# An attention and expert kernel on eight cores: one load's place, zero products, and four pieces of work in other places

## The chip, the cores and the metric

One Trainium2 chip with 8 cores. Each core has its own engines: TensorE (PE, matmuls; PEld is its weight load), VectorE (DVE), ScalarE (ACT), GpSimd (POOL) and SyncE (SP, here a DMA issuer), with SBUF and PSUM as memories. All cores run the same program on their own two of the sixteen batches. The metric is the device time of the slowest core in microseconds (us).

## What is computed

The input is 16 x 512 x 128. The reference, cut to its frame:

```python
def attn(x):                                  # B, T=512, C=128; 16 heads of 64
    q, k, v = heads(x @ Wq), heads(x @ Wk), heads(x @ Wv)
    q, k = rmsnorm(q, q_rms_w), rmsnorm(k, k_rms_w)
    omega_eff = softplus(omega) * slopes
    gate = softplus(einsum('bthd,hd->bht', k, u / norm(u)) / sqrt(D))
    bias = -dist * omega_eff[:, None, None] * gate[:, :, None, :]   # dist = i - j, causal
    return merge(softmax(q @ k.T / sqrt(D) + bias) @ v) @ Wproj

x = x + layernorm(attn(layernorm(x)))
x = x + layernorm(moe(layernorm(x)))          # 16 experts, 4 kept, and a shared one
```

## The kernel before

A core handles two batches, t = 0 and t = 1, of 512 tokens each. A prologue loads and normalises batch 0, turns x (`xT`, L1167), projects the first heads (`qk0`, L1038 to L1040: three matmuls for a product that is split into a high and a low part), and makes the gate weights. Two iterations follow, each over eight slots m, one for a pair of heads: the products q k^T (`products`, L1061) in three units with the bias added by small bf16 matmuls (`positions`, L1068), the exponentials on ScalarE (L751), the causal mask on GpSimd, and the outputs P V (`pv`, L1116). Into each slot a table puts other pieces of work: `FIRST_SLOTS` for t = 0 and `SECOND_SLOTS` for t = 1. A tail finishes the second batch.

Pieces have short names: `tq` and `tk` are the turns of a pair's q and k (L1045), `ty` the turn of a pair's output (L1124), `qk0`, `qk1`, `v0`, `v1` are projected chunks (0 and 1: first and second half of the heads; a v chunk is 128 tokens by 512 columns), `gl` the gate logits (L1201), `al` the turn of the bias columns (L1159). `TURNS_AHEAD` says how many pieces of a slot stand ahead of the third unit of the products; the rest stand behind it. Every engine takes the pieces in the order of the same tables. The pieces use four PSUM banks (`ps_work`) in turn, by a piece's place in the table: a piece waits until the one four places before it has been read.

Each engine has one queue in program order, and semaphores tie them together. In the prologue TensorE issues `zero_products`: products of a zeroed tile into a bank that is not read, nine ahead of the turn of x, five behind it, two behind the gate logits. A zero product is two matmul records. `turn_u` (L1017) turns the 16 normalised rows of u, VectorE copies them into columns (`u_columns`, L1481), and `gate_weights` multiplies Wk by them (L1024, eight records of two columns each time). VectorE scales the result (`wg`, L1488), which `gl` needs. `omega_slopes` (L1542, L1544) is two small steps on VectorE. GpSimd makes the reciprocal root for u (`u_rnorm`) ahead of `unit_u` (L1473).

The `consts` load holds the identity that every turn on TensorE uses, with positions, slopes and coefficients: 79 KB. It is the first of four loads on ScalarE's DMA queue (L696); x and the first weights are on SyncE's queue. TensorE waits for `consts` ahead of the turn of x, VectorE in `u_squares`, GpSimd ahead of its copy of the identity.

Of the kernel before, what the change touches and what calls it, by code (L numbers as in the profile page):

```python
# [86 lines left out]
    return [placed(t, p) for p in SLOTS[t][m] if p[0] != "pv"]  # L87


TURNS_AHEAD = {0: (3, 2, 2, 3, 4, 3, 3, 3), 1: (2, 3, 3, 3, 4, 3, 3, 0)}  # L90


def ahead_of_third_unit(t, m):
# [39 lines left out]
def build(nc, x, Wq, Wk, Wv, WkT, Wproj, k_rms_w, omega, u, router_wT, e_bias, gate_up_T, down_T,  # L133
# [22 lines left out]
    at = 0  # L156
# [6 lines left out]
    with ExitStack() as ctx:  # L163
# [31 lines left out]
        const = sb("consts", [P, P + NT + H + 2 * NT + 2])  # L195
# [26 lines left out]
        al = sb("alibi_tok", [P, NT * AL_STEP - GROUP], BF16)  # L222
# [75 lines left out]
        for k, (name, n) in enumerate(LATE.items()):  # L298
            at = 2 * BANK + 32 * k
# [393 lines left out]

        @block.scalar
        def _(act):
            act.dma_start(const[:, :], consts).then_inc(consts_in, 16)  # L696
            for dst, src in [(u_heads[:, :], u), (wk_b[:, :], k_rms_w.partition_broadcast(H))]:
                act.dma_start(dst, src).then_inc(u_in, 16)
            act.dma_start(omega_b[:, :], omega.partition_broadcast(P)).then_inc(omega_in, 16)
            act.preload_act_table_set("natural_log_exp_and_others")  # L700

            def split_w(k, g):
# [301 lines left out]
        def _(pe):  # L1004
            def zero_products(n):

                for _ in range(n):
                    pe.matmul(ps_s[1][1][:, 0:P], yp[0][:, 0, :], yp[0][:, 0, :], start=True, stop=True)

            pe.wait_ge(pool_setup, 2)  # L1010
            zero_products(9)
            pe.wait_ge(consts_in, 16)

            def turn_u():
# [56 lines left out]
            def first_units(t, m):  # L1071

                pe.wait_ge(q_lo_ready, nth(t, 0, PAIRS, m))
                pe.wait_ge(k_lo_ready, nth(t, 0, PAIRS, m))
                products(t, m, 0)
                if t == 0 and m == 0:
                    piece(-1, "al", 0)
                products(t, m, 1)
                if m % 4 == 0:
                    pe.wait_ge(alT_ready, nth(t, 0, 2, m // 4))  # L1080
                if t == 0 and m == 2:
                    pe.wait_ge(rest_alT_ready, 1)
                if t == 0 and m < PAIRS // 2:
                    pe.wait_ge(al_rows_ready, m + 1)
                for k in range(2):
                    for b in range(2):
                        at = b * D + k * GROUP
                        positions(t, m, k, UNITS[k][0], b, slice(at, at + GROUP)).then_inc(scores_ready, 1)
# [153 lines left out]
            def prologue():  # L1242

                for kind, i in PROLOGUE:
                    if kind == "al":
                        continue
                    piece(-1, kind, i)
                    if (kind, i) == ("xT", 0):
                        zero_products(5)
                    if (kind, i) == ("qk0", 1):  # L1250
                        turn_u()
                    if (kind, i) == ("qk0", 3):
                        gate_weights(0)
                    if (kind, i) == ("v0", 0):
                        gate_weights(1)
                    if (kind, i) == ("gl", 0):
                        zero_products(2)

            def iteration(t):

                for m in range(PAIRS):
                    first_units(t, m)
                    for kind, h in pvs(t, m):
                        piece(t, kind, h)
                    for at, kind, i in ahead_of_third_unit(t, m):
                        piece(at, kind, i)
                    third_unit(t, m)
                    for at, kind, i in behind_third_unit(t, m):
                        piece(at, kind, i)

            def tail():

# [136 lines left out]
        def _(dve):  # L1409
# [445 lines left out]
            def prologue():  # L1855

                piece(-1, "xT", 0)
                u_squares()
                split_w("q", 0)
                unit_u()  # L1860
                piece(-1, "qk0", 0)
                u_columns()
                piece(-1, "qk0", 1)
                mean_squares(-1, 1, 0, 0)
                piece(-1, "qk0", 2)
                root_fixed(-1, 1, 0, 0)
                scale_pair(-1, 1, 0, 0)
                piece(-1, "qk0", 3)
                mean_squares(-1, 1, 0, 1)
                omega_slopes()  # L1870
                gate_weights()
                root_fixed(-1, 1, 0, 1)
                scale_pair(-1, 1, 0, 1)
                gate_logits(-1, 1)
                piece(-1, "tk", 0)
                alibi_columns(-1, 1, 0, between=lambda: piece(-1, "tq", 0))
                scale_pair(-1, 1, 1, 1)
                scale_pair(-1, 1, 1, 0)
                piece(-1, "qk0", 4)
                piece(-1, "qk0", 5)  # L1880
# [273 lines left out]
```

## Time and profile before

| | us |
|---|---|
| median of 3 runs | 243.43 (243.2 to 243.44) |
| the profiled execution | 242.86 |
| its span, slowest core (core 6) | 241.1 |
| spans of the eight cores | 237.4 to 241.1 |

| engine, core 6 | busy us | share of the span |
|---|---|---|
| PE | 229.5 | 95% |
| PEld | 194.5 | 81% |
| DVE | 178.0 | 74% |
| ACT | 145.5 | 60% |
| POOL | 59.2 | 25% |

The profile is of one execution. Busy shares are means over stages: a stage's own limit is read from the wait that ends last in it. A busy PE is not a PE at its full rate, since its clock can be granted in part; the granted clock stands beside the busy time in the views by stretch. An operation's idle time before it, with what ended it, stands in square brackets.

### The profile page before, as it was taken

Reading aid. Unit: us, or ns where it says so; the run is one execution under the profiler, and the core shown is the slowest. Engines: PE = TensorE matmul, PEld = TensorE weight load, DVE = VectorE, ACT = ScalarE, POOL = GpSimd, SP = SyncE. Lnnn points to the kernel's source line nnn. Section 1 sums busy time; section 2 is a strip of 40 time slices with the busy share of each in tenths; the row PEclk is TensorE's granted clock in tenths of the full one; section 3 lists DMA queues with packets and bytes.
Section 4 is the critical chain, followed back from the end, with each engine's and each line's share of the span. In section 5 each row is a group of like instructions: output and inputs, shape, how many; then the busy total and the mean of one; then the engine's idle time right before and its main releaser. Section 6 shows DMA issues by size and latency. Waiting matters only on the chain.

```text
span 241.1 us, 6842 instructions; the slowest of 8 cores (237.4 to 241.1 us)
## 1 busy us (share of the span) xinstructions
PE 229.5 (95%) x2735; PEld 194.5 (81%) x2735; DVE 178.0 (74%) x511; ACT 145.5 (60%) x318; POOL 59.2 (25%) x117
## 2 busy tenths in 40 slices
PE   6789999999999999899999999999999999999992
PEld 6789777877788788687898788787868888998892
DVE  1797679769877858877708894889597668579864
ACT  2575898997888979669807768646446131423220
POOL 2522525271130320203302331303032012100062
PEclk9985999999999999999999999999999999999999
DMA  5799001000000000000000000000000000000002
GB/s 146 200 318 255 7 4 43 3 4 0 3 1 5 1 3 3 0 3 3 1 3 0 3 4 3 0 3 0 4 0 3 3 0 3 0 3 1 0 8 81
DMA packets 5231, 6.78 MB, mean 28 GB/s; under 512 B 880, under 2 KB 3312, under 8 KB 5200
## 3 DMA queue, kind: packets, MB, share of 16 engines
q1 hardware_dynamic: 4848, 6.24, 8.8%
q8 instruction: 22, 0.36, 0.6%
q10 hardware_dynamic: 352, 0.10, 0.3%
q14 instruction: 9, 0.07, 0.1%
HBM read 5.82 MB, written 0.52 MB: 26 GB/s over the span
## 4 chain that ended last, share of the span: by engine, by line
PE 61%; DVE 19%; ACT 9%; issue 4%; POOL 3%; DMA 2%; POOLq 0%; ACTq 0%; DVEq 0%
PE ps_work L1116 13%; PE ps_scores L1061 11%; PE ps_work L1038 6%; PE ps_work L1045 5%; PE ps_work L1040 5%; PE ps_work L1039 5%; PE ps_work L1279 3%; PE ps_work L1212 3%; PE ps_scores L1068 2%; ACT probs L751 2%; DMA xin<-in_x 2%; DVE qk L1608 2%; ACT sq L837 2%; PE ps_scores L1288 2%; PE ps_work L1124 2%
## 5 line engine op out<-in xcount | busy, mean ns | idle before, releaser
L626 POOL TENSOR_SCALAR_AFFINE_SELECT probs<-probs 128x384 f32<-128x384 f32 x64 | 30.2, 506 | 103.8 <-ACT probs L751 103.8
L751 ACT ACTIVATE probs<-ps_scores 128x384 f32<-128x384 f32 (+1 forms) x96 | 43.5, 531 | 18.1 <-PE ps_scores L1068 18.1
L1116 PEld LDWEIGHTS ps_work<-v,probs 128*64 128x64 f32 x1280 | 38.7, 138 | 4.1 <-issue 2.6
L1116 PE MATMUL ps_work<-v,probs 128*64 128x65 f32 x1280 | 40.8, 223 | 0.6 <-DVE th L1799 0.6
L1061 PE MATMUL ps_scores<-q_lo,k_hi 64*128 64x256 f32 (+2 forms) x128 | 24.3, 375 | 0.0
L1608 DVE TENSOR_TENSOR qk<-qk,rms 128x512 f32<-128x512 f32 x32 | 23.7, 779 | 0.1
L1038 PE MATMUL ps_work<-w_lo,xT_hi 128*128 128x512 f32 (+1 forms) x56 | 22.8, 407 | 0.0
L837 ACT ACTIVATE sq<-ps_work 128x512 f32<-128x512 f32 x32 | 19.9, 622 | 2.5 <-PE ps_work L1040 2.0
L1061 PE MATMUL ps_scores<-q_hi,k_hi 64*128 64x256 f32 (+2 forms) x128 | 20.9, 320 | 0.0
L1061 PE MATMUL ps_scores<-q_hi,k_lo 64*128 64x256 f32 (+2 forms) x128 | 20.9, 321 | 0.0
L1039 PE MATMUL ps_work<-w_hi,xT_lo 128*128 128x512 f32 (+1 forms) x56 | 20.8, 372 | 0.0
L1040 PE MATMUL ps_work<-w_hi,xT_hi 128*128 128x512 f32 (+1 forms) x56 | 20.8, 371 | 0.0
L1587 DVE TENSOR_REDUCE ssq<-sq 128x8 f32<-128x512 f32 x24 | 16.1, 681 | 5.4 <-ACT sq L837 5.2
L1061 PEld LDWEIGHTS ps_scores<-q_lo,k_hi 64*128 64x128 f32 x128 | 12.1, 185 | 8.7 <-issue 7.2
L1045 PE MATMUL ps_work<-consts,qk 128*128 128x128 f32 x128 | 18.1, 283 | 0.5 <-DVE qk L1608 0.5
L1568 DVE SCALAR_TENSOR_TENSOR q_lo<-ps_work,wqk,q_hi 128x512 fp32r<-128x512 f32 x16 | 12.0, 747 | 7.7 <-ACT q_hi L761 7.6
L761 ACT ACTIVATE q_hi<-ps_work,wqk 128x512 fp32r<-128x512 f32 x16 | 11.0, 689 | 8.6 <-PE ps_work L1045 8.6
L1045 PEld LDWEIGHTS ps_work<-consts,qk 128*128 128x128 f32 x128 | 14.2, 144 | 1.8 <-issue 1.0
L827 ACT ACTIVATE qk<-ps_work 128x512 f32<-128x512 f32 x24 | 15.3, 639 | 0.0
L1562 DVE TENSOR_TENSOR y_pair<-ps_work,rsum 128x256 f32<-128x256 f32 x32 | 13.6, 424 | 2.1
L1038 PEld LDWEIGHTS ps_work<-w_lo,xT_hi 128*128 128x128 f32 x56 | 11.1, 198 | 2.5 <-issue 1.2
L1061 PEld LDWEIGHTS ps_scores<-q_hi,k_hi 64*128 64x128 f32 x128 | 12.2, 185 | 0.7
(236 smaller groups left out, 492.1 us busy)
## 6 DMA issues: line engine op xcount, KB each, us to landing
hT<-in_gate_up_T SPq DMA_DIRECT2D x3, 256.0 KB, 6.7
dn<-in_down_T SPq DMA_DIRECT2D x1, 576.0 KB, 8.7
xin<-in_x SPq DMA_DIRECT2D x2, 256.0 KB, 3.7
hT<-in_Wk SPq DMA_DIRECT2D x2, 256.0 KB, 5.5
hT<-in_Wq SPq DMA_DIRECT2D x2, 256.0 KB, 6.0
hT<-in_Wv SPq DMA_DIRECT2D x2, 256.0 KB, 5.2
probs<-in_WkT SPq DMA_DIRECT2D x1, 512.0 KB, 5.5
wp<-in_Wproj SPq DMA_DIRECT2D x1, 512.0 KB, 8.8
```

What stands on the lines that cost most here:

```text
L626: last = pool.affine_select(out=v, in_=v, compare_op=ALU.is_ge, fill=0.0, base=0, pattern=[[0, len(cols)], [1, P]], channel_multiplier=-1)
L751: act.activation(pr[2 * (m % 2) + b][:, c0:c0 + n], ps_s[(3 * m + k) % 2][b][:, skipped:skipped + n], ACT.Exp).then_inc(exp_ready, 1)
L827: act.activation((k_tok if is_k(i) else q_tok)[:, tile_of(i), g * HG:(g + 1) * HG, 0:D], bank(t, kind, i)[:, :].rearrange("p (h d) -> p h ...
L837: act.activation(sq[i % 2][:, :], bank(t, kind, i)[:, :], ACT.Square).then_inc(sq_ready, 1)
L1038: pe.matmul(dst, lhs_hi, rhs_lo, start=True, stop=False)
L1039: pe.matmul(dst, lhs_lo, rhs_hi, start=False, stop=False)
L1040: return pe.matmul(dst, lhs_hi, rhs_hi, start=False, stop=True)
L1045: last = pe.transpose(dst[:, n * P:(n + 1) * P], tok[:, n, 2 * m:2 * m + 2, :].rearrange("p h d -> p (h d)"), ident[:, :])
L1061: pe.matmul(ps_s[n_unit % 2][b][:, c:c + n], lhs[half_of(b), keys], rhs[half_of(b), queries], start=c == 0 and lhs is kh and rhs is ql, st ...
L1116: last = pe.matmul(y[rows_, i * P:i * P + VW], pr[h % 4][:, at:at + P // 2], vg[g][:, j, c:c + VW], start=(j == 0), stop=(j == i))
L1587: dve.tensor_reduce(ssq[:, 1 - is_k(i), tile_of(i), :], sq[i % 2][:, :].rearrange("p (h d) -> p h d", d=D), AX_X, ALU.add).then_inc(ssq_re ...
L1608: dve.tensor_tensor(tokens, tokens, rms[:, g, :, 1 - is_q, in_group].unsqueeze(3).to_broadcast([P, NT, 2, D]), ALU.mult).then_inc(q_scaled ...
```

## The change

Seven edits: the `consts` load goes from first to last on ScalarE's queue; eleven zero products and not nine stand ahead of the turn of x, and two more between `tk` and `gl`; `turn_u` moves from behind `qk0` 1 to behind `qk0` 2 on TensorE; on VectorE `u_columns` moves behind the first mean of squares and `omega_slopes` ahead of `unit_u`; `v1` chunk 0 stands first in slot 3 of batch 0, ahead of the third unit; and the column turn `al` 0 of batch two, which stood at the end of slot 7, is issued in slot 0 of t = 1 after the first unit's products. Nothing else that is computed changes.

```diff
-    [("tq", 4), ("tk", 4), ("ty", 1), ("v1", 0), ("v1", 1), ("v1", 2), ("v1", 3), ("al", 1)],
+    [("v1", 0), ("tq", 4), ("tk", 4), ("ty", 1), ("v1", 1), ("v1", 2), ("v1", 3), ("al", 1)],
...
-TURNS_AHEAD = {0: (3, 2, 2, 3, 4, 3, 3, 3), 1: (2, 3, 3, 3, 4, 3, 3, 0)}
+TURNS_AHEAD = {0: (3, 2, 2, 4, 4, 3, 3, 3), 1: (2, 3, 3, 3, 4, 3, 3, 0)}
...
-            act.dma_start(const[:, :], consts).then_inc(consts_in, 16)
             for dst, src in [(u_heads[:, :], u), (wk_b[:, :], k_rms_w.partition_broadcast(H))]:
                 act.dma_start(dst, src).then_inc(u_in, 16)
             act.dma_start(omega_b[:, :], omega.partition_broadcast(P)).then_inc(omega_in, 16)
+            act.dma_start(const[:, :], consts).then_inc(consts_in, 16)
...
-            zero_products(9)
+            zero_products(11)
...
-                if t == 0 and m == 0:
-                    piece(-1, "al", 0)
+                if m == 0:
+                    piece(t - 1, "al", 0)
...
-                    if (kind, i) == ("qk0", 1):
+                    if (kind, i) == ("qk0", 2):
                         turn_u()
...
-                    if (kind, i) == ("gl", 0):
+                    if (kind, i) in (("tk", 0), ("gl", 0)):
                         zero_products(2)
...
-                        piece(at, kind, i)
+                        if (kind, i) != ("al", 0):
+                            piece(at, kind, i)
...
                 split_w("q", 0)
+                omega_slopes()
                 unit_u()
                 piece(-1, "qk0", 0)
-                u_columns()
                 piece(-1, "qk0", 1)
                 mean_squares(-1, 1, 0, 0)
+                u_columns()
...
                 mean_squares(-1, 1, 0, 1)
-                omega_slopes()
                 gate_weights()
```

VectorE in the prologue, from the split of Wq on (w_lo); L1473 is u's unit rows, L1481 u's columns, L1542 and L1544 omega's steps, L1584 sums of squares, L1496 the mean. Before:

```order
L1447 TENSOR_TENSOR w_lo<-hT,w_hi 128x512
L1473 SCALAR_TENSOR_TENSOR probs<-probs 16x64
L1584 TENSOR_REDUCE ssq<-sq 128x2x4
L1481 COPY probs<-ps_scores 64x8 x2
L1584 TENSOR_REDUCE ssq<-sq 128x2x4
L1496 SCALAR_TENSOR_TENSOR msq<-ssq,first_eps 128x4x4
L1584 TENSOR_REDUCE ssq<-sq 128x2x4
```

And now (every line from here on is numbered one higher):

```order
L1448 TENSOR_TENSOR w_lo<-hT,w_hi 128x512
L1543 SCALAR_TENSOR_TENSOR r_ga<-omega_b,r_ga 128x16
L1545 TENSOR_TENSOR w_alibi<-r_ga,consts 128x16
L1474 SCALAR_TENSOR_TENSOR probs<-probs 16x64
L1585 TENSOR_REDUCE ssq<-sq 128x2x4 x2
L1497 SCALAR_TENSOR_TENSOR msq<-ssq,first_eps 128x4x4
L1482 COPY probs<-ps_scores 64x8 x2
```

Omega's two steps came ahead of u's unit rows; u's columns went behind the second sum and the mean.

TensorE in slot 3 of batch 0, from the outputs of heads 4 and 5 (L1116) on; the lines L1038 to L1040 with 512 columns are one value chunk. Before:

```order
L1116 MATMUL ps_work<-v,probs 64x65 x40
L1045 MATMUL ps_work<-consts,qk 128x128 x8
L1124 MATMUL ps_work<-consts,y_pair 128x128 x4
L1061 MATMUL ps_scores<-q_lo,k_hi 128x256 x2
L1061 MATMUL ps_scores<-q_hi,k_lo 128x256 x2
```

And now:

```order
L1116 MATMUL ps_work<-v,probs 64x65 x40
L1038 MATMUL ps_work<-w_lo,xT_hi 128x512
L1039 MATMUL ps_work<-w_hi,xT_lo 128x512
L1040 MATMUL ps_work<-w_hi,xT_hi 128x512
L1045 MATMUL ps_work<-consts,qk 128x128 x8
L1124 MATMUL ps_work<-consts,y_pair 128x128 x4
L1061 MATMUL ps_scores<-q_lo,k_hi 128x256 x2
```

The first value chunk stands ahead of the turns of q and k (L1045) now.

TensorE at the start of batch two's first slot, behind the last value chunk of slot 7 (L1040); L1159 is the turn of the bias columns. Before:

```order
L1040 MATMUL ps_work<-w_hi,xT_hi 128x512
L1159 MATMUL ps_work<-ident_bf,alibi_tok 128x128 x4
L1061 MATMUL ps_scores<-q_lo,k_hi 128x512 x2
L1061 MATMUL ps_scores<-q_hi,k_lo 128x512 x2
L1061 MATMUL ps_scores<-q_hi,k_hi 128x512 x2
L1061 MATMUL ps_scores<-q_lo,k_hi 128x384 x2
```

And now:

```order
L1040 MATMUL ps_work<-w_hi,xT_hi 128x512
L1061 MATMUL ps_scores<-q_lo,k_hi 128x512 x2
L1061 MATMUL ps_scores<-q_hi,k_lo 128x512 x2
L1061 MATMUL ps_scores<-q_hi,k_hi 128x512 x2
L1159 MATMUL ps_work<-ident_bf,alibi_tok 128x128 x4
L1061 MATMUL ps_scores<-q_lo,k_hi 128x384 x2
```

The turn moved behind the products of the first unit.

## Rows read from the trace of the kernel before

**Rows 1.** Spans and mean granted TensorE clock of two of the eight cores.

```profile
core 2: 237.4 us, clock 0.998
...
core 6: 241.1 us, clock 0.986
```

**Rows 2.** Core 6 by stretch: us, busy of PE, PEld, DVE, ACT, POOL; clock, DMA, GB/s.

```profile
15.00:18.00 3.00, 2.32 (x18) 2.11 (x16) 2.77 (x10) 2.23 (x6) 0.00 (x0) 0.78 1.01 310
18.00:21.00 3.00, 3.00 (x15) 3.00 (x16) 2.10 (x10) 0.77 (x5) 0.77 (x1) 0.50 1.06 240
```

**Rows 3.** TensorE's timeline, core 6, prologue: start us, length us, operation [idle before].

```profile
1.22 4.21 PE L1008 MATMUL ps_scores<-y_pair 128*128 128x128 f32 x18 [1.22 <-POOL y_pair L587]
7.17 1.09 PE L1167 MATMUL ps_work<-consts,normed 128*128 128x128 f32 x4 [1.75 <-DVE normed L1454]
...
13.40 0.95 PE L1024 MATMUL ps_scores<-probs 128*128 128x2 f32 x8
...
17.14 1.86 PE L1201 MATMUL ps_work<-wg,xT 128*128 128x16 f32 x8 [0.68 <-DVE wg L1488]
18.84 1.20 PE L1008 MATMUL ps_scores<-y_pair 128*128 128x128 f32 x4
...
23.38 0.55 PE L1061 MATMUL ps_scores<-q_lo,k_hi 64*128 64x512 f32 x2
```

**Rows 4.** The same timeline on core 2, the core that ends first.

```profile
6.05 0.82 PE L1167 MATMUL ps_work<-consts,normed 128*128 128x128 f32 x4 [1.00 <-DVE normed L1454]
...
15.76 1.04 PE L1201 MATMUL ps_work<-wg,xT 128*128 128x16 f32 x8 [0.68 <-DVE wg L1488]
16.64 0.69 PE L1008 MATMUL ps_scores<-y_pair 128*128 128x128 f32 x4
...
19.58 0.50 PE L1061 MATMUL ps_scores<-q_lo,k_hi 64*128 64x512 f32 x2 [0.39 <-DVE q_lo L1568]
```

**Rows 5.** VectorE's timeline, core 6, prologue.

```profile
11.35 0.34 DVE L1473 SCALAR_TENSOR_TENSOR probs<-probs 16x64 f32<-16x64 f32 x1 [0.44 <-POOL probs L607]
...
12.21 0.32 DVE L1481 COPY probs<-ps_scores 64x8 f32<-64x8 f32 x2
12.56 0.69 DVE L1584 TENSOR_REDUCE ssq<-sq 128x8 f32<-128x512 f32 x1
13.28 0.29 DVE L1496 SCALAR_TENSOR_TENSOR msq<-ssq,first_eps 128x16 f32<-128x16 f32 x1
...
16.41 0.17 DVE L1542 SCALAR_TENSOR_TENSOR r_ga<-omega_b,r_ga 128x16 f32<-128x16 f32 x1
```

**Rows 6.** DMA issues of core 6, first 12 us: KB each, us from issue to landing.

```profile
xin<-in_x SPq DMA_DIRECT2D x1, 256.0 KB, 4.6
...
consts<-in_consts ACTq DMA_DIRECT2D x1, 79.0 KB, 4.4
...
omega_b<-in_omega ACTq DMA_DIRECT2D x1, 8.0 KB, 4.5
```

**Rows 7.** ScalarE's queue, core 6, the last of its four loads.

```profile
2.29 0.44 ACTq L699 DMA_DIRECT2D omega_b<-in_omega  x1
```

**Rows 8.** TensorE's timeline, core 6, slot 3 of batch 0 and batch two's start.

```profile
55.96 1.23 PE L1045 MATMUL ps_work<-consts,qk 128*128 128x128 f32 x8 [0.52 <-DVE qk L1608]
...
61.86 0.38 PE L1159 MATMUL ps_work<-ident_bf,alibi_tok 128*128 128x128 bf16 x4
...
101.00 0.38 PE L1159 MATMUL ps_work<-ident_bf,alibi_tok 128*128 128x128 bf16 x4 [0.73 <-DVE alibi_tok L1692]
...
103.06 2.55 PE L1116 MATMUL ps_work<-v,probs 128*64 128x65 f32 x80
```

**Rows 9.** VectorE's timeline, core 6, the same two places.

```profile
56.62 0.42 DVE L1562 TENSOR_TENSOR y_pair<-ps_work,rsum 128x256 f32<-128x256 f32 x1
...
61.26 0.46 DVE L1692 TENSOR_TENSOR alibi_tok<-alibi_rest,alibi_tok 128x32 bf16<-128x32 f32 x2
...
101.89 2.13 DVE L1852 COPY v<-ps_work 128x512 f32<-128x512 f32 x3
```

## The prediction

> **What bounds the kernel now.** First the spans of all cores: they run the same program on the same amount of data, and yet they differ by 3.7 us. Core 6 ends last; core 2 ends first, with a granted clock close to 1 [rows 1]. Read the clock by stretches next: on core 6 it falls to 0.50, the lower of the two levels (1.2 and 2.4 GHz), towards 18 us and stays there to 21 us and beyond [rows 2]. By the same view it falls on six of the eight cores between 15 and 18.2 us, and two keep it, core 2 among them. Then compare TensorE's timelines of core 6 and core 2 [rows 3, 4]. From the first turn of x (L1167) to the first attention scores (L1061), core 6 takes 23.38 - 7.17 = 16.21 us and core 2 takes 19.58 - 6.05 = 13.53 us. What is left behind the first scores is 241.1 - 23.4 = 217.7 us on the one and 237.4 - 19.6 = 217.8 us on the other. So a core's time is: when its x has come, plus a prologue of 13.5 or some 16 us, plus a body of 217.8 us. In the body TensorE hardly stops; the two stalls that this change aims at are 0.52 us at 55.96 and 0.73 us at 101.00 [rows 8].
>
> The profiled execution took 242.86 us, 1.76 over its span; the median of the runs is 243.43 us, 0.57 more. I add up differences on the profiled core and take them off the median.
>
> **Constants last on ScalarE's queue.** Now x needs 4.6 us from issue to landing and the constants 4.4 us, both issued at 0.79 us, so they land together [rows 6]. Behind three small loads the constants go out at 2.29 us, in the place that omega has now [rows 7]. Gain: at 310 GB/s [rows 2] 79 KB are 0.25 us of transfer that no longer share the way with x. I take -0.25; the ends are 0 and 4.6 x 79/335 = -1.1 us. Price: the constants hold the identity that the turn of x needs. Omega, from the same place, takes 4.5 us, and 2.29 + 4.5 = 6.8 us. Core 6 needs the identity at 7.17 - 0.25 = 6.9 us, so there it costs nothing, with 0.1 us to spare. On core 2, which turns x at 6.05 us [rows 4], it costs some 0.5 to 0.75 us, but that core is 3.7 us ahead. If 79 KB need longer than omega's 8 KB, the late cores pay too: up to 0.6 us.
> The Trainium skill (Trainium Kernel Development and Optimization, Key Constraints) says that DMAs from all queues run on the same 16 DMA engines and interleave. By that x gains its share and the constants lose theirs, whichever queue issues them, as in the sum above.
>
> **Eleven zero products at the start.** The first nine are 18 matmuls in 4.21 us on core 6, 0.234 us each; four more take 0.94 us and end at 6.4 us, before the turn of x at 6.9 [rows 3]. That is free there. The turn itself took 1.09 us on core 6 and 0.82 on core 2 [rows 3, 4], which points to a slow array just before. If the longer run of zeros has raised the clock by then, the turn gives 0.27 us, and the five zeros behind it some more. I take -0.3 us (0 to -0.55).
>
> **u's turn and columns, omega, and two zeros.** VectorE stands idle for 0.44 us before u's unit rows (L1473), and omega's two steps at 0.17 us and a little fit in there; they leave their place at 16.41 us, right before the gate weights, which come 0.41 us sooner [rows 5]. That part costs nothing: the idle time hides it. u's columns (L1481) move behind a sum (0.69 us) and a mean (0.29 us): VectorE ends the mean at about 13.5 us and the columns at 13.8 us, where they were ready at 12.5. TensorE wants them for its first small gate product (L1024), which stood at 13.40 us; it no longer waits for u's turn, comes there at about 13.1 us, and now waits until 13.9. So a new stall of about 0.8 us opens there, the gate products start 0.5 us later, and the stall of 0.68 us before the logits (L1201) closes: they could start at 17.14 - 0.68 + 0.5 = 16.96 us, with the gate weights ready at 16.6. Into this place go two zeros, four matmuls: 0.5 us at the full clock (core 2: 0.69 for four, with the end of the last), 1.20 at half [rows 3, 4]. At the full clock TensorE has cover: core 2 waits 0.39 us for VectorE's q before the first scores [rows 4], and VectorE's chain loses omega's 0.41 us and wins 0.2 to 0.3 from the columns, so this edit is worth -0.2 to +0.3 us. At half the clock TensorE itself is the chain, and the zeros cost 1.2 - (0.68 - 0.5) = 1.0 us at most, part of which comes back because the array's busy time also brings the clock back. For the slowest core, which I expect to fall still, I take +0.3 us (-0.2 to +1.0).
>
> **A value chunk in the first batch's slot 3.** TensorE waits 0.52 us for scaled q at 55.96 [rows 8]; a value chunk of 0.7 to 0.8 us now fills that. But the pieces share four PSUM banks in turn. The chunk moves each by one: the turn of k now takes the bank of head 4's output, which VectorE reads until 56.62 + 0.42 = 57.04 us [rows 9]. So k's turn starts at 57.1 and not at about 56.55, ScalarE also evacuates the chunk before q, and the chain that hangs on them (q's and k's low parts, then batch one's second bias columns) ends 0.1 to 0.3 us after its 61.72 [rows 9]. TensorE waits for that chain already, at 61.86 [rows 8]. The time won ends in that wait: +0.15 us (-0.52 if the chain had slack after all, +0.45).
>
> **Batch two's column turn after the first scores.** The turn at 101.00 waits 0.73 us for VectorE [rows 8]. Now 0.8 us of score products go ahead of it, and the turn starts at the same 101.0. ScalarE's copy of the columns then has one unit of products less to hide behind, so the bias products come at about 102.15. What is late next is a PSUM bank: head 14's output needs the one that VectorE frees with the first of three copies, at 101.89 + 2.13/3 = 102.60 [rows 9]. Head 14 started at 103.06 [rows 8]: -0.4 us (-0.3 to -0.73). Behind it VectorE waits for TensorE again, so this moves to the end.
>
> **Sum:** -0.25 - 0.3 + 0.3 + 0.15 - 0.4 = -0.5 us, or 242.9 us.
>
> **The rivals.** (a) The clock stays up on all cores. For it: the six falls come right behind the 0.68 us wait that the change fills. Against it: core 2 had the same wait and kept its clock [rows 4], and the change opens a stall of its own 3 us before. Core 6 would be as fast as core 2: 13.53 - 16.21 = -2.7 us, with the start (-0.25) and the two slots (-0.25): 240.2 us. The Trainium skill (TensorE: Matmul & The Clock Gate, Part 1) says that the slow clock is the default and that sustained activity releases it. By that rule the added zeros count as work and this case would follow; the trace agrees on core 6, where the clock returns after busy work, but it does not settle which stall makes it fall.
> (b) The cores whose x comes late keep their clock, an earlier core falls. Such a core turns x about 1 us sooner: -1.0 - 0.5, 241.9 us.
> (c) Slower: the clock falls before the two new zeros, which then run at half speed on TensorE's own chain: +1.0 and not +0.3, and if the low clock lasts longer for the light work ahead of it, as much again: 243.6 to 244.6, say 244.1 us. It decides from where the fall comes ahead of those zeros, that is ahead of the end of k's turn.
> (d) The constants come last of all and TensorE waits for them everywhere: the sum loses 0.25 and adds up to 0.6: 243.2 to 243.8, say 243.4 us.
>
> **How the numbers follow.** A measurement here tells 0.2% (0.49 us) from no change. My forecast has 0.47, and since it lies on that bound, 0.17 of it count as faster and 0.30 as same. (a) 0.10, (b) 0.20, both faster; (c) 0.14, slower; (d) 0.09, 0.06 same and 0.03 slower. Faster 0.47, same 0.36, slower 0.17. The range goes from 241.0, which leaves out (a), to 244.1, which leaves out half of (c) at most. The forecast's own range is 242.2 to 243.5, by the ends of its terms.
>
> **What would show it.** In the changed profile: x's turn on the slowest core at 6.8 to 7.0 us and waiting for VectorE, not for the constants; an idle of about 0.7 us before the first L1024 and none before the logits; granted clocks of some cores still near 0.98; k's turn at pair 4 late by a bank; no wait of 0.73 us at batch two's columns. The forecast is wrong if the granted clocks all read 0.99 or more (a), if four zeros before the logits take 1.2 us on the slowest core (c), or if x's turn waits for a DMA (d).

## The result, and the profile after

The changed kernel takes 244.46 us (median of five runs, 244.22 to 244.72) where the kernel before took 243.43 on the same chip: a ratio of 1.0056, 95% interval 1.0038 to 1.0074. It is slower by 1.0 us by the medians and 1.4 us by the ratio (0.9 to 1.8), and 0.4 us above the upper end of the forecast's range. The ratios here leave out runs in which one half of the chip was disturbed; since that also drops some runs of which a single core was late, the tables give the median of all runs too.

The spans and clocks of four of the eight cores in the changed kernel's profile (span 242.5, execution 244.22 us):

```profile
core 0: 242.5 us, clock 0.986
...
core 2: 240.2 us, clock 0.998
...
core 4: 241.6 us, clock 0.986
...
core 7: 239.3 us, clock 0.993
```

Core 0 ends last. Its stretches, with the columns of [rows 2]: the clock falls towards 18 us and is at its lower level from there to beyond 24 us.

```profile
15.00:18.00 3.00, 3.00 (x23) 2.87 (x24) 2.60 (x8) 2.10 (x8) 0.00 (x0) 0.95 1.04 250
18.00:21.00 3.00, 3.00 (x17) 3.00 (x15) 1.59 (x8) 1.30 (x4) 0.78 (x1) 0.50 1.00 235
21.00:24.00 3.00, 3.00 (x16) 3.00 (x16) 2.07 (x8) 1.37 (x5) 0.00 (x0) 0.50 0.52 197
```

TensorE's timeline of core 0, beside [rows 3]:

```profile
8.13 1.11 PE L1167 MATMUL ps_work<-consts,normed 128*128 128x128 f32 x4 [1.85 <-DMA consts<-in_consts]
...
14.88 1.05 PE L1024 MATMUL ps_scores<-probs 128*128 128x2 f32 x8 [0.53 <-DVE probs L1482]
...
18.01 1.06 PE L1008 MATMUL ps_scores<-y_pair 128*128 128x128 f32 x4
18.86 1.73 PE L1201 MATMUL ps_work<-wg,xT 128*128 128x16 f32 x8
...
24.79 0.50 PE L1061 MATMUL ps_scores<-q_lo,k_hi 64*128 64x512 f32 x2
```

Three things are new. The turn of x waits for the constants; it does so on all eight cores, which start it at 6.5 to 8.1 us (before: 5.7 to 7.2). The first gate product waits 0.53 us for u's columns (0.37 to 0.61 us on seven of the eight cores, not on core 2). And the wait of 0.68 us ahead of the logits (L1201) is gone, with the two added zeros at 18.01, here at half speed. The fall itself comes late, at about 17.7 us, 2.8 us behind the end of the new wait; cores 1 and 4 fall in the same stretch, at about 16.1 and 16.6 us. From x's turn to the first scores core 0 needs 24.79 - 8.13 = 16.66 us; behind them 242.5 - 24.8 = 217.7 us are left, as before.

Why the wait at L1024 is there, from VectorE's timeline of core 0 (L1482 copies u's columns, now behind a sum and a mean):

```profile
9.91 0.69 DVE L1830 TENSOR_TENSOR xT_lo<-ps_work,xT_hi 128x512 fp32r<-128x512 f32 x1 [3.43 <-ACT xT_hi L874]
...
13.11 1.26 DVE L1585 TENSOR_REDUCE ssq<-sq 128x8 f32<-128x512 f32 x2
14.40 0.18 DVE L1497 SCALAR_TENSOR_TENSOR msq<-ssq,first_eps 128x16 f32<-128x16 f32 x1
14.50 0.32 DVE L1482 COPY probs<-ps_scores 64x8 f32<-64x8 f32 x2
```

The landing times on core 0 (KB, us from issue to landing), beside [rows 6]: the constants, issued at 2.29 us, need 5.8 us, and omega needs 6.1 where it took 4.9 on this core before.

```profile
xin<-in_x SPq DMA_DIRECT2D x1, 256.0 KB, 2.9
...
consts<-in_consts ACTq DMA_DIRECT2D x1, 79.0 KB, 5.8
...
omega_b<-in_omega ACTq DMA_DIRECT2D x1, 8.0 KB, 6.1
```

TensorE at the two slots, core 0, beside [rows 8]: k's turn waits for its bank, the bias columns come 0.38 us late, and at batch two's columns (102.67) there is no wait any more. The view ends at 105 us, so its last row counts only a part of head 14's products.

```profile
58.47 0.66 PE L1045 MATMUL ps_work<-consts,qk 128*128 128x128 f32 x4 [0.35 <-DVE y_pair L1563]
...
63.43 0.38 PE L1159 MATMUL ps_work<-ident_bf,alibi_tok 128*128 128x128 bf16 x4 [0.38 <-DVE alibi_tok L1693]
...
102.67 0.40 PE L1159 MATMUL ps_work<-ident_bf,alibi_tok 128*128 128x128 bf16 x4
...
104.21 0.98 PE L1116 MATMUL ps_work<-v,probs 128*64 128x65 f32 x26
```

### The profile page after: what moved, and what is told of

The parts are those of the page before. It is cut to its first block, busy times and chain, and to the rows that moved or that the text cites. A ratio compares the mean times of both kernels' runs of the same rounds, so it can differ in the third digit from the quotient of the medians.

```text
span 242.5 us, 6858 instructions; the slowest of 8 cores (239.3 to 242.5 us)
## 1 busy us (share of the span) xinstructions
PE 231.4 (95%) x2743; PEld 196.0 (81%) x2743; DVE 178.6 (74%) x511; ACT 145.8 (60%) x318; POOL 59.3 (24%) x117
## 4 chain that ended last, share of the span: by engine, by line
PE 67%; DVE 17%; ACT 5%; issue 4%; DMA 2%; POOL 2%; ACTq 1%; POOLq 0%; DVEq 0%
PE ps_work L1116 15%; PE ps_scores L1061 12%; PE ps_work L1038 6%; PE ps_work L1045 5%; PE ps_work L1040 5%; PE ps_work L1039 5%; PE ps_work L1280 3%; PE ps_work L1212 3%; DMA consts<-in_consts 2%; PE ps_scores L1068 2%; PE ps_work L1124 2%; PE ps_scores L1289 2%; ACT q_hi L761 1%; DVE q_lo L1569 1%; PE ps_work L1201 1%
## 5 line engine op out<-in xcount | busy, mean ns | idle before, releaser
L1116 PEld LDWEIGHTS ps_work<-v,probs 128*64 128x64 f32 x1280 | 38.7, 138 | 4.2 <-issue 2.4
L1116 PE MATMUL ps_work<-v,probs 128*64 128x65 f32 x1280 | 40.8, 223 | 0.7 <-DVE th L1800 0.6
L1038 PE MATMUL ps_work<-w_lo,xT_hi 128*128 128x512 f32 (+1 forms) x56 | 22.9, 408 | 0.0
L1040 PE MATMUL ps_work<-w_hi,xT_hi 128*128 128x512 f32 (+1 forms) x56 | 20.7, 369 | 0.0
L1588 DVE TENSOR_REDUCE ssq<-sq 128x8 f32<-128x512 f32 x24 | 16.1, 682 | 5.4 <-ACT sq L837 5.2
L1045 PE MATMUL ps_work<-consts,qk 128*128 128x128 f32 x128 | 18.3, 285 | 0.3 <-DVE y_pair L1563 0.3
L1045 PEld LDWEIGHTS ps_work<-consts,qk 128*128 128x128 f32 x128 | 14.4, 145 | 1.7 <-DVE y_pair L1563 0.6
L1563 DVE TENSOR_TENSOR y_pair<-ps_work,rsum 128x256 f32<-128x256 f32 x32 | 13.6, 425 | 2.1
L1038 PEld LDWEIGHTS ps_work<-w_lo,xT_hi 128*128 128x128 f32 x56 | 11.1, 198 | 2.6 <-issue 1.2
L1038 PE MATMUL ps_work<-xnT_lo,gu_hi 128*128 128x512 f32 (+1 forms) x34 | 12.7, 373 | 0.0
```

Source lines behind the costliest of these rows:

```text
L1038: pe.matmul(dst, lhs_hi, rhs_lo, start=True, stop=False)
L1040: return pe.matmul(dst, lhs_hi, rhs_hi, start=False, stop=True)
L1045: last = pe.transpose(dst[:, n * P:(n + 1) * P], tok[:, n, 2 * m:2 * m + 2, :].rearrange("p h d -> p (h d)"), ident[:, :])
L1116: last = pe.matmul(y[rows_, i * P:i * P + VW], pr[h % 4][:, at:at + P // 2], vg[g][:, j, c:c + VW], start=(j == 0), stop=(j == i))
L1588: dve.tensor_reduce(ssq[:, 1 - is_k(i), tile_of(i), :], sq[i % 2][:, :].rearrange("p (h d) -> p h d", d=D), AX_X, ALU.add).then_inc(ssq_re ...
```

## The experiments

My first theory after the result was "late identity": the whole loss is the wait for the constants. The rival was "zeros and clock". Each table gives the medians of all runs, the ratio to the kernel before on the same chip with its interval, and **held**: in how many cores of the runs under 250 us the mean clock was 0.995 or more. In the kernel before that is 291 of 1048, or 0.28, over all its runs beside these.

**The first four.** e1 is the changed kernel with the constants first again; e2, e3 and e4 are the kernel before with one part each.

```diff
 e2: constants last on ScalarE's queue (e1 takes this back in the changed kernel)
-            act.dma_start(const[:, :], consts).then_inc(consts_in, 16)
...
+            act.dma_start(const[:, :], consts).then_inc(consts_in, 16)
 e3: batch two's column turn with its first score products, and no longer at the end of slot 7
-                if t == 0 and m == 0:
-                    piece(-1, "al", 0)
+                if m == 0:
+                    piece(t - 1, "al", 0)
...
 e4: slot 3's order, and TURNS_AHEAD 4 there
-    [("tq", 4), ("tk", 4), ("ty", 1), ("v1", 0), ("v1", 1), ("v1", 2), ("v1", 3), ("al", 1)],
+    [("v1", 0), ("tq", 4), ("tk", 4), ("ty", 1), ("v1", 1), ("v1", 2), ("v1", 3), ("al", 1)],
```

e1. 

> The changed kernel with one line back: the constants lead ScalarE's queue again, all else of the change stays. Theory 'late identity': the whole loss is the turn of x waiting for the constants, which begins 0.4 to 2.4 us later than it could. Then the turn of x starts at 5.7 to 7.2 us again and waits for VectorE, and the time is 242.3 to 243.2 us (before 243.43, less the two slots' 0.25, with the zeros and u's columns worth -0.5 to +0.3). Rival 'zeros and clock': the loss comes from the added zeros, the new stall ahead of the first gate product and the clock falls behind them. Then the turn of x is early again and the time is still 244 us or more.

e2. 

> The kernel before with one line moved: the constants go out last on ScalarE's queue. Theory 'late identity': the turn of x waits for the constants on all cores, starts at 6.5 to 8.1 us, and the time is 244.2 to 244.9 us, 0.8 to 1.4 over before. Rival 'zeros and clock': x lands sooner and the turn waits little, 243.2 to 243.6 us.

e3. 

> The kernel before with batch two's column turn alone moved behind its first score products. Both theories: the wait of 0.73 us ahead of it goes, head 14's output comes 0.4 us sooner, 243.0 us (242.7 to 243.4). If the body does not keep the gain, 243.4 us.

e4. 

> The kernel before with the value chunk alone moved ahead of q's turn in slot 3 (and the turns' lead there four and not three). Theory: the 0.52 us wait for scaled q is filled, the turn of k waits for its bank and the chain to the bias columns ends later, +0.15 us, 243.4 to 243.8 us. Rival: the chain has slack, the gain stays, -0.5 us, 242.9 us.

| run | median (n) | before | ratio, 95% interval | held |
|---|---|---|---|---|
| e1 constants first again | 244.57 (7) | 243.03 | 1.0056, 1.0033 to 1.0079 | 11 of 48 |
| e2 constants last alone | 243.93 (12) | 243.03 | 1.0032, 1.0017 to 1.0047 | 24 of 96 |
| e3 column turn alone | 242.73 (12) | 243.03 | 0.9988, 0.9971 to 1.0006 | 21 of 88 |
| e4 value chunk alone | 243.22 (12) | 243.03 | 1.0010, 0.9996 to 1.0023 | 28 of 96 |

The constants cost 0.8 us alone, but my theory fell: with them first again the changed kernel gains nothing. TensorE of e1, core 4 (span 242.2), and below it the stretches of that core:

```profile
6.24 1.08 PE L1167 MATMUL ps_work<-consts,normed 128*128 128x128 f32 x4
...
12.96 1.05 PE L1024 MATMUL ps_scores<-probs 128*128 128x2 f32 x8 [0.54 <-DVE probs L1482]
...
17.57 1.06 PE L1008 MATMUL ps_scores<-y_pair 128*128 128x128 f32 x4
18.42 1.73 PE L1201 MATMUL ps_work<-wg,xT 128*128 128x16 f32 x8
...
24.47 0.50 PE L1061 MATMUL ps_scores<-q_lo,k_hi 64*128 64x512 f32 x2
```

```profile
12.00:15.00 3.00, 2.46 (x15) 2.07 (x14) 2.82 (x10) 2.83 (x7) 0.56 (x1) 0.85 0.97 300
15.00:18.00 3.00, 3.00 (x16) 2.91 (x15) 1.66 (x7) 1.20 (x4) 0.00 (x0) 0.50 0.95 285
...
21.00:24.00 3.00, 3.00 (x16) 3.00 (x16) 2.02 (x11) 1.43 (x4) 0.00 (x0) 0.50 0.84 300
```

x's turn starts 1.9 us earlier than on core 0 of the changed kernel, and the first scores come 0.3 us earlier only. What eats the rest lies between: a wait of 0.54 us for u's columns, and some 1 us behind it the clock falls, to stay low for 10 us. Six of the eight cores fall between 13.8 and 15.8 us in this profile; in the kernel before the late falls came from 15.6 us on. So the rival stands as far as the new stall goes; whether the zeros belong to it the next runs tell.

**Parts alone, and two other places for the constants.** e5 and e6 are the kernel before with one part, e7 and e8 the changed kernel.

```diff
 e5: zero_products(9) -> (11), and two behind ("tk", 0)
 e6: turn_u behind ("qk0", 2), u_columns behind mean_squares, omega_slopes ahead of unit_u
 e7: constants issued ahead of omega
 e8: constants on SyncE's queue
             sp.dma_start(xin[:, :, :], x_v[0]).then_inc(x_loaded, 16)
+            sp.dma_start(const[:, :], consts).then_inc(consts_in, 16)
```

e5. 

> The kernel before with the zeros alone: eleven and not nine ahead of the turn of x, and two more ahead of the logits. Theory 'late identity': the zeros are hidden or fill idle time, 243.0 to 243.6 us. Rival 'zeros and clock': the two zeros ahead of the logits run at half speed on TensorE's own chain, 1.1 us for four matmuls, and the time is 244.0 to 244.6 us. If the zeros hold the clock up on all cores, 240 to 241 us.

e6. 

> The kernel before with u's turn, u's columns and omega's steps moved, nothing else. Both theories: a new stall of about 0.5 us ahead of the first gate product, the stall of 0.68 us ahead of the logits goes, 243.2 to 243.7 us. If the clock falls behind the new stall on every core, 244 us or more.

e7. 

> The changed kernel with the constants one place further ahead on ScalarE's queue: behind u and the two k weights, ahead of omega, issued at 1.8 and not at 2.3 us. If the lateness goes by the moment of issue alone, the turn of x starts 0.5 us sooner than in the changed kernel (6.0 to 7.6 us) and the time is 243.9 us. If the constants land late because the weights of SyncE's queue are ahead of them by then, the gain is less than 0.3 us: 244.2 to 244.5 us.

e8. 

> The changed kernel with the constants on SyncE's queue, right behind x and ahead of the weights. If what counts is that the constants are issued ahead of the weights, they land at 4.5 to 5.5 us, x at 4 us, the turn of x waits for VectorE and starts at 5.7 to 6.8 us, and the time is 242.0 to 243.0 us, no slower than with the constants first on ScalarE's queue. Against it: every weight behind them is issued some 0.6 us later, and if the first weights then end the k projection's wait, 243.2 to 243.6 us.

| run | median (n) | before | ratio, 95% interval | held |
|---|---|---|---|---|
| e5 zeros alone | 244.21 (5) | 242.87 | 0.9891, 0.9874 to 0.9909 (of two runs) | 25 of 32 |
| e6 u and omega alone | 243.54 (12) | 242.87 | 1.0026, 0.9999 to 1.0053 | 8 of 96 |
| e7 constants third | 244.28 (6) | 242.87 | 1.0076, 1.0052 to 1.0101 | 9 of 48 |
| e8 constants behind x | 245.71 (4) | 242.87 | 1.0124, 1.0110 to 1.0139 | 8 of 32 |

e5 is open by its time: in two runs no core fell and it took 240.05 and 240.27 us, in two others one core or more did and it took 244.21 and 244.86. But its clocks are plain, and the opposite of e6's. e8 speaks against "late identity" most sharply: x's turn starts at 5.8 to 6.4 us, by the mean of the cores (6.1) earlier than in any other kernel here, and it is the slowest. Its latest core, core 3:

```profile
6.24 0.82 PE L1167 MATMUL ps_work<-consts,normed 128*128 128x128 f32 x4 [0.22 <-DVE normed L1455]
...
14.38 1.05 PE L1024 MATMUL ps_scores<-probs 128*128 128x2 f32 x8 [1.48 <-DVE probs L1482]
```

The first gate product waits on all eight cores, 0.53 to 1.48 us (on core 5 for a load, on the others for u's columns), and six of them fall from 13.6 us on. Six cores also wait 0.73 to 1.32 us ahead of the first projection (L1038); e5, e6 and e7 show no such wait, so not all of e8's loss need come from the late columns. In e7 the constants land no earlier for leaving earlier (x's turn at 7.0 to 8.1 us, waiting for them everywhere).

**The two waits.** The new theory: the zeros fill the wait ahead of the logits and hold the clock, and the wait for u's columns takes that back. e9 and e10 are the changed kernel with u's turn and columns back, e9 with the constants first as well; e11 and e12 are the kernel before with one half of the zeros.

```diff
 e10 (and e9)
-                    if (kind, i) == ("qk0", 2):
+                    if (kind, i) == ("qk0", 1):
                         turn_u()
...
+                u_columns()
                 piece(-1, "qk0", 1)
                 mean_squares(-1, 1, 0, 0)
-                u_columns()
 e11: two zeros behind ("tk", 0).  e12: zero_products(11)
```

e9. 

> The changed kernel with two parts back: the constants lead ScalarE's queue, and u's turn and columns stand where they stood; zeros, omega and both slots stay changed. New theory 'two waits': TensorE waits in the changed kernel for the late constants and then 0.5 us for u's columns, and the second of these makes the clock fall; the zeros, without either wait, hold the clock up on most cores. Then no wait stands ahead of the first gate product, most cores read a clock of 0.995 or more, and the time is 239.5 to 240.5 us where no core falls and about 243.5 to 244.5 where one does. Rival 'the zeros hurt': the run with the zeros alone held its clock by chance, and the time is 244 us or more with several cores at 0.986 and below.

e10. 

> The changed kernel with u's turn and columns alone where they stood; the constants stay last. 'Two waits': the turn of x still waits for the constants and starts at 6.5 to 8.1 us, but no 0.5 us wait ahead of the first gate product, so no fall of the clock from 14 us on; what is left is the constants' lateness, 1.0 to 1.5 us over the run with both undone, 241 to 242 us. Rival 'constants alone': the loss is theirs and u's place does not matter, 244.2 to 244.7 us as in the changed kernel.

e11. 

> The kernel before with the two zeros ahead of the logits alone, nine at the start. If it is the 0.68 us wait ahead of the logits that makes the clock fall, filling it holds the clock up: 240 to 240.5 us, most cores at 0.995 or more. If the clock falls for what lies ahead of that place, the zeros run at half speed on the cores that fell: 243.5 to 244.5 us.

e12. 

> The kernel before with eleven zeros at the start, none added ahead of the logits. If the start's idle time is what brings the later fall, the clock holds: 240 to 241 us. If the wait ahead of the logits does, nothing changes: 242.7 to 243.3 us with falls on most cores from 15 to 18 us.

| run | median (n) | before | ratio, 95% interval | held |
|---|---|---|---|---|
| e9 both undone | 242.04 (12) | 242.92 | 0.9918, 0.9885 to 0.9951 | 85 of 96 |
| e10 u's columns back | 241.29 (12) | 242.92 | 0.9950, 0.9922 to 0.9978 | 80 of 96 |
| e11 two zeros alone | 241.84 (12) | 242.92 | 0.9930, 0.9897 to 0.9963 | 77 of 96 |
| e12 eleven zeros alone | 242.37 (13) | 242.92 | 0.9981, 0.9956 to 1.0005 | 31 of 104 |

e10 is the decisive run: one move taken back, and the kernel is faster than before. Core 1 of e10 (span 238.5, clock 1.000):

```profile
7.14 0.66 PE L1167 MATMUL ps_work<-consts,normed 128*128 128x128 f32 x4 [0.86 <-DMA consts<-in_consts]
...
13.44 0.95 PE L1024 MATMUL ps_scores<-probs 128*128 128x2 f32 x8
...
16.78 1.02 PE L1201 MATMUL ps_work<-wg,xT 128*128 128x16 f32 x8
...
20.99 0.50 PE L1061 MATMUL ps_scores<-q_lo,k_hi 64*128 64x512 f32 x2 [0.43 <-DVE q_lo L1569]
```

The wait for the constants is still there; the one at L1024 is not, the logits take 1.02 and not 1.73 us, and x's turn to first scores takes 13.85 us. e11 shows which zeros do it: of the 0.68 us wait ahead of the logits 0.24 are left (core 6), and the share of cores that hold goes from 0.28 to 0.80. Eleven at the start leave it at 0.30.

```profile
15.56 0.61 PE L1008 MATMUL ps_scores<-y_pair 128*128 128x128 f32 x4
16.41 1.03 PE L1201 MATMUL ps_work<-wg,xT 128*128 128x16 f32 x8 [0.24 <-DVE wg L1488]
```

e9's median is not below e10's: three of its twelve runs took 243.7 to 246.8 us, each with at least one core that fell, and five took 240.0 to 240.5. It has a wait of its own at u's turn, where omega's steps now stand ahead of u's unit rows; here on core 2:

```profile
11.12 0.20 PE L1017 MATMUL ps_scores<-consts,probs 16*64 16x16 f32 x1 [0.88 <-DVE probs L1474]
```

This row is a warning. The wait stands on seven of e9's eight cores (0.87 to 0.91 us) and on five of e10's, it is longer than the one at L1024, and no core fell behind it in this profile: all eight read 0.995 or more. So the length of a wait alone does not decide whether a fall follows. What the runs show is that most cores keep their clock when the waits at two later places, ahead of the gate products and ahead of the logits, are gone or filled; why these count and the one at u's turn does not, they don't tell.

**Idle time or order, and a version that is faster.** e13 and e17 are the changed kernel; e14 to e16 and e18 are the kernel before with the parts that paid.

```diff
 e13
+                u_columns()
                 mean_squares(-1, 1, 0, 0)
-                u_columns()
 e17
                     if (kind, i) == ("qk0", 3):
+                        zero_products(2)
                         gate_weights(0)
 e14: e5 and e3 together.  e15: e14 and e2.  e16: e11 and e3.  e18: e14, three zeros behind ("tk", 0)
```

e13. 

> The changed kernel with one DVE step moved: u's columns ahead of the mean of squares and no longer behind it; u's turn on TensorE stays where the change put it, the constants stay last. 'Two waits': the 0.53 us wait ahead of the first gate product shrinks by the mean's 0.3 us to about 0.2 us, fewer falls from 14 us on, 241.5 to 243.5 us. If the wait's size does not matter but only the order of TensorE's work, it stays at 244.2 to 244.7 us.

e14. 

> The kernel before with the parts alone that paid: eleven zeros, two zeros ahead of the logits, batch two's column turn; constants first, omega, u and the value chunk as before. If the gains add up: 239.7 us where no core falls (240.05 less 0.3), a median of 240 to 241.5 us, below the run with consts last and u's columns back. If the longer run of zeros at the start makes a rare deep fall more frequent, the median is 242 us or more with single cores at 0.975.

e15. 

> The same as the run with the zeros and the column turn, and the constants last. Left of the change are then omega's steps, u and the value chunk undone. If the constants' lateness is paid in full once the clock holds: turn of x at 6.9 to 8.0 us, waiting for the constants, 1.0 us over that run, 240.7 to 242 us. If late constants bring falls of their own, 243 us or more. If the even start helps the clock, no slower than that run.

e16. 

> The kernel before with the two zeros ahead of the logits and batch two's column turn, nine zeros at the start. With eleven useless: same as the run with eleven, 241.0 to 241.6 us (241.84 less 0.3). If eleven zeros help: 0.3 to 1 us slower than that run.

e17. 

> The changed kernel, u's columns late as the change has them, with two more zeros (four matmuls, 0.5 us at the full clock) ahead of the first gate product, where TensorE waits 0.53 us. If idle time at that place is what makes the clock fall, filling it holds the clock without any move: no fall from 14 us on on most cores, 241 to 242.5 us, near the run with u's columns back. If it is the place of u's turn or the late constants, it stays at 244 to 245 us.

e18. 

> The run with eleven zeros, two ahead of the logits and the column turn, with a third zero ahead of the logits, which fills the 0.24 us of wait that is left there. If that wait still brings falls: more cores hold their clock than 0.8 of them, median 240.2 to 241.2 us. If 0.24 us is harmless and the rest of the falls comes from elsewhere: no change, 241.0 to 242.0 us.

| run | median (n) | before | ratio, 95% interval | held |
|---|---|---|---|---|
| e13 columns ahead of the mean | 243.77 (12) | 242.93 | 1.0029, 1.0012 to 1.0047 | 38 of 88 |
| e17 zeros ahead of the gate | 242.58 (12) | 243.00 | 0.9979, 0.9955 to 1.0002 | 63 of 96 |
| e14 zeros and column turn | 241.57 (12) | 242.93 | 0.9936, 0.9912 to 0.9961 | 74 of 96 |
| e15 and constants last | 241.53 (7) | 242.93 | 0.9934, 0.9907 to 0.9961 | 38 of 48 |
| e16 two zeros and column turn | 241.89 (12) | 242.93 | 0.9944, 0.9917 to 0.9971 | 78 of 96 |
| e18 three zeros | 241.87 (11) | 243.00 | 0.9924, 0.9886 to 0.9963 | 70 of 80 |

e17 keeps the changed order and the late columns and only fills the idle time (core 7, the slowest):

```profile
13.24 0.61 PE L1008 MATMUL ps_scores<-y_pair 128*128 128x128 f32 x4
13.93 1.05 PE L1024 MATMUL ps_scores<-probs 128*128 128x2 f32 x8
```

None of its eight cores fell in the profile (clocks 0.996 to 1.000), and over all runs 0.66 held. With the changed order the held share is 0.35 in the changed kernel (14 of 40, 0.53 us idle), 0.43 in e13 (0.33 us) and 0.66 filled. The step from 0.35 to 0.43 is within chance, and e13 moved the median less than I expected; the step to 0.66 is not. So the falls come for the most part from the idle time at this place, and not from the order of the work; e10, with the old order, holds more (0.83), so a part may be left to the order.

The held share alone does not tell why the changed kernel is slower than the one before (0.35 and 0.28); the length of the falls does. A mean clock below 0.981 means some 9 us or more at the lower level: (1 - 0.981) x 240 / 0.5. Of the kernel before's cores 12 of 1048 read that, none of 96 in e10, e11 and e17 each, but 9 of 40 in the changed kernel, 24 of 48 in e1, 12 of 96 in e6, 11 of 48 in e7, 16 of 32 in e8 and 11 of 88 in e13, the six kernels in which the first gate product waits for late columns. The constants alone (e2) bring 9 of 96.

e14, e15, e16 and e18 are each 0.6 to 0.8% faster than the kernel before by the ratios and 0.4 to 0.6% by the medians of all runs, and by the ratios 1.1 to 1.3% faster than the changed kernel. Among themselves, and beside e10, they can't be told apart; the third zero (e18) did not lower the median, and its held share (70 of 80 beside e14's 74 of 96) is not clearly higher. The late constants of e15 cost nothing that the median shows, though the mean span of its cores is 0.5 us longer (238.4 and 237.9).

## Why the forecast was wrong

**What bounds the kernel** was read rightly: start, prologue and a body of 217.7 us still add up. That the six falls came right behind the 0.68 us wait is true only roughly: on cores 4 and 6 they came inside it, on core 0 some 1.7 us behind its end.

**The step that failed** is the third term, "For the slowest core, which I expect to fall still, I take +0.3 us (-0.2 to +1.0)", for u's turn, columns, omega and two zeros. I saw the new stall ahead of L1024 (0.8 us forecast, 0.53 measured on core 0) and the closed one ahead of L1201, but charged both by their length on TensorE's path. What they cost is the clock behind them. In the changed kernel the move of u's turn and columns alone is worth 0.9950 / 1.0056 = 0.989, or 2.6 us (1.5 to 3.7 with both intervals at their ends). The two zeros alone are worth -0.7% or -1.7 us (e11; -1.1 us by the medians), which I had as a cost. For the whole term there is an estimate: with the other parts at what they measured alone, 1.36 - 0.78 (constants) + 0.46 (eleven zeros) - 0.24 (value chunk) + 0.29 (column turn) = +1.1 us are left for it, and +1.9 in e1, where the constants are first. Both lie above its upper end of +1.0, the first only just. Omega's steps, which were to cost nothing, go with the longer wait at u's turn in e9 and e10 (0.87 to 0.91 us on most cores; in the kernel before 0.32 to 0.38 on four cores and 0.88 on one).

**Constants last.** The sign was wrong too. I took the landing of 8 KB from the same place, 2.29 + 4.5 = 6.8 us, for that of 79 KB; core 0 shows 2.29 + 5.8 = 8.1 us. That x gains came true in the profile (3.5 us from issue to landing by the mean of the cores, 3.9 before), but the turn then waited for the constants. Alone the move costs 0.32%, +0.8 us and not -0.25 (e2). Taking it back does not win the changed kernel's loss back (e1), and where the clock holds the median does not show it (e15).

**Eleven zeros**: -0.3 us forecast, -0.19% or -0.5 us measured, with an interval that reaches zero (e12). The way to it, a faster turn of x on the slowest core, did not come: the turn took 1.11 us on core 0 behind 22 zero matmuls, 1.09 on core 6 before.

**The slots.** Value chunk +0.15 forecast, +0.10% or +0.24 us measured, zero not excluded; by the profile it went as worked out, with k's turn late by a bank and the bias columns late behind it, except that [rows 8] show no wait at 61.86 yet: the chain had no slack there, and the wait is new. Column turn -0.4 forecast, -0.12% or -0.3 us measured, zero not excluded; the wait of 0.73 us is gone. Behind the first scores the whole body takes the 217.7 us that it took before, so the two slots together gained nothing that these profiles show.

**The rivals.** (d)'s wait came on all eight cores; I priced it at up to 0.6 us, and alone it was 0.8. (c) is what the slowest core shows: the fall ahead of the two added zeros, 1.06 us for four matmuls at 18.01, and its 244.1 us is the nearest of my numbers to 244.46. I gave it too little, 0.14. The closeness is in part luck, since (c) keeps the constants at -0.25 and alone they cost +0.8. (a) had the right cause: fill the wait ahead of the logits and most cores keep their clock, and its 240.2 us is what e5 takes when none falls, in part by luck, as e5 has neither the start nor the slots that (a) counts. What I set against it, the change's own stall 3 us before, decides. I had both halves and did not put them together: where the wait moved to the gate products and the constants came early (e1), six falls began at 13.8 to 15.8 us and the last ended at 25.8; in the kernel before the late falls began at 15.6 to 18.1 and the last ended at 23.5.

The single parts measured alone add up to +0.32 - 0.12 + 0.10 - 0.70 - 0.19 + 0.26 = -0.33%; the whole gives +0.56%. The difference, 0.89%, is just the gain of the zeros, which the wait for u's columns cancels. That it comes out so exactly is luck: e1 has no late constants, and its whole is +0.56% all the same.

**Left open**: how the constants' place enters. On the cores that hold it costs some 0.6 to 0.7 us: their mean span is 238.45 us in the changed kernel and 237.72 in e1, 238.57 in e10 and 237.98 in e9. But the slowest core sets the time, and it was no better in e1, where long falls were more frequent. With the constants late, four cores of the changed kernel's profile fell at 7.5 to 8.5 us already, the four that had waited longest for x's turn (2.23 to 2.36 us; the others 0.36 to 1.85), and none of these fell again later. In e2 three cores fell early and all three fell again, as did the two that fell early in the kernel before (cores 3 and 7, at 7.7 to 7.8 us). No run here tells why.

Nor do the runs show why 12 to 23% of the cores still fall in the best versions. One of the two falls in e11's profile, on core 3, came behind a wait of 0.41 us ahead of the first gate product, for the load of Wk's transpose; but waits of 0.58 us in e16 (core 6) and 0.90 us in e18 (core 1) for the same load brought none. With a held share of 0.8, if cores fell independently, all eight would hold in 0.8^8 = 0.17 of the runs; in e10, e11, e14 and e16 it was 6 of 48. So few runs reach 240 us, and the medians stay some 1.5 us above.

## What to carry to other kernels

Where a profile shows the clock falling behind a short wait of TensorE, price a change that moves such waits by the clock and not by the wait: here 0.5 us of idle time was worth 2.6 us. Not every wait matters (in e9's profile 0.87 to 0.91 us at u's turn brought no fall). Look for idle time ahead of the place where the falls begin, and fill it (four matmuls on data that are there), and read the clocks, before moving work into another gap; and on eight cores judge by how many hold the clock and by how long the others fall, since the slowest sets the time. For a load that is moved back in a queue, take the landing time of a load of its size, with the larger loads that it now follows.

## What the runs showed of the hardware that was not expected

Waits of about half a microsecond in dense work brought stretches at the lower level, 1.2 GHz, at two places of this kernel, and a longer one at a third place did not (e9). The lag varied, from inside the wait (before, cores 4 and 6) to 2.8 us behind it (changed kernel, core 0). With 0.54 us of wait core 4 of e1 ran low from about 14 to 24 us, in which TensorE was busy throughout. Products on zeros in the wait raised the held share (e11, e17). The Trainium skill (TensorE: Matmul & The Clock Gate, Part 1) says that "the default state is throttled, and activity releases the throttle"; e11 and e17 agree, with held shares of 0.80 and 0.66 against 0.28 and 0.35 when zeros fill a wait; core 4 of e1 does not, as its clock stayed low for 10 us of busy time.

The load times moved together: on core 0 omega's 8 KB, issued 0.49 us sooner than before, landed at 1.80 + 6.1 = 7.9 us, hardly ahead of the constants behind it (8.1), where they had landed at 2.29 + 4.9 = 7.2 us. No run here separates the queue from the weights that were under way at the time; e7 shows only that leaving 0.5 us sooner did not bring the constants in sooner.

The clock in the view by stretch seems to miss a low stretch at the start. In the changed kernel it reads 1.00 on cores 0 and 2 from 8 to 11 us, but their ten zero matmuls behind x's turn took 2.14 and 2.34 us, as on the four cores that read 0.50 there (2.30 to 2.34), and not 1.28 as on cores 1 and 4. So an early low stretch is better read from the length of equal matmuls.
